# Indirect gathers over 127 partitions of a 128-partition ring

## The chip, the cores and the metric

The kernel runs on one core of one Trainium2 chip. A core has engines that run side by side and meet only at semaphores: TensorE (PE, with PEld for its weight loads), VectorE (DVE), ScalarE (ACT), GpSimd (POOL) and SyncE (SP), and sixteen DMA engines that move bytes between HBM and the on-chip memory. The metric is the device time of one execution in microseconds, lower is better.

## The reference

32 images with 77 text tokens each go through two layers. Everything is float32.

```python
h = concat([tokenize(x), txt], axis=1)             # 49 patch tokens + 77 text tokens = 126 rows of 128
h = h + causal_attention_0(layernorm(h))
h = h + moe_32_experts_top2(layernorm(h))
h = h + attention_1(layernorm(h))
h = h + product_key_memory(layernorm(h))           # the last step, below
```

The last step gathers rows of two tables. For each of the 126 tokens of an image and each of 8 heads it finds the 8 best of 128 x 128 products of keys, so 64 row numbers per token:

```python
indices = take_along_axis(all_idx, best_pos)       # (tokens, 8 heads, 8)
x = einsum('nd,nhkd->nhk', q_tok, w_down_embed[indices])
vals = gelu(x) * softmax(best_s)
out = einsum('nhk,nhkd->nd', vals, w_up_embed[indices])
```

## The kernel before

Two images make a pair; there are 16 pairs (`PAIRS`). An image has S = 126 tokens, which lie on 126 partitions. The work on a pair is cut into four pieces that run for different pairs at the same time: `a` (tokens and attention 0), `b` (experts `m0` to `m16`, attention 1, keys and best products), `e` and `x` (the gathered rows) and `z` (the end of `e`, one turn later). One turn of the main loop works on `z` of pair p-1, `e` and `x` of pair p, `b` of pair p+1 and `a` of pair p+2. Before it comes a turn with `a` alone and one with `a` and `b` (the table `START`), behind it three turns that run empty.

On each of PE, ACT and DVE the order of the pieces in a turn is written out by hand (the table `SCHEDULE`); an engine that waits in one piece holds up all pieces behind it. GpSimd and SyncE have short programs of their own.

The two tables lie side by side in HBM as `rows`, 256 floats (1 KB) per row number. The gathers of a pair are cut into 8 quarters (`NQ`, numbers 0 to 7), four for each image of the pair, of 16 gathers each (`QK`). One gather, issued by GpSimd, takes one column of `idx`, one row number per partition, and brings one row to each partition of `ring`. `ring` has four slots (`SLOTS`) of 16 rows. `idx` is set to zero once at the start on all 128 partitions and afterwards written on partitions 0 to 125 alone, so the last partitions always gather row 0, and nobody reads what they bring.

What makes whom wait around the gathers:

- GpSimd waits for `idx_ready[0]` before quarter 0 and for `idx_ready[1]` before quarter 4, and before each quarter k for `up_mm`, that is until PE has used up the slot's last tenant, four quarters earlier.
- DVE's `e_dots` of quarter k waits until all 16 gathers of the quarter have landed (`gathered`, 16 counts for each gather), then multiplies each row with the token's vector and sums (line 1177); ACT takes the tanh, DVE makes `val`, ACT builds 16 diagonal matrices (line 854) and PE multiplies them with the other half of the rows (`e_up`, line 425) and so adds them up.
- The second image's row numbers are made in the turn itself: on DVE `x_idx1` stands behind the dots of quarter 7 of the pair before (`z_dots7`), the expert steps m1 to m16 and `b_norm2`:

```python
"dve": z_dots7a z_dots7b z_values7a b_norm1 a_x a_cs b_router a_enh z_sum1 m1 e_take m2 ...
       ... m16 a_k b_norm2 x_best1a a_scoresb x_best1b x_softmax x_idx1 e_dots1a ...
       ... e_dots5b b_keys0a b_keys0b b_best0a b_best0b ... a_out e_values5a b_idx0 ...
```

- The first image's numbers for the next pair come from `b_idx0`, behind the dots of quarter 5.

Of the kernel before, what the change touches and what calls it, by code (L numbers as in the profile page):

```python
# [37 lines left out]
S = NTOK + NTXT  # L38
# [19 lines left out]
SLOTS = 4  # L58
# [108 lines left out]
def fusion_program(nc, patches, txt, packs, rows, out):  # L167
    ctx = ExitStack()
    with ctx:
        def sb(name, shape, dt=F32):  # L170
            return ctx.enter_context(nc.sbuf_tensor("s_" + name, shape, dt))
# [82 lines left out]
        idx = sb("idx", [128, 2, KPT], U32)  # L254
        ring = sb("ring", [128, SLOTS, QK, 2 * D])
# [95 lines left out]
        NQ, HQ = QUARTERS, QUARTERS // 2  # L351
# [12 lines left out]
        @block.gpsimd  # L364
        def _(pool):
            with pool.Fori(0, PAIRS) as pair:
                for k in range(NQ):
                    if k % HQ == 0:

                        pool.wait_ge(idx_ready[k // HQ].sem, idx_ready[k // HQ].at(pair, 1))  # L370
                        pool.sem_inc(passed_pool, 1)

                    pool.wait_ge(up_mm.sem, up_mm.at(pair, k - SLOTS + 1))
                    pool.sem_inc(passed_pool, 1)
                    for r in range(QK):
                        col = (k % HQ) * QK + r
                        pool.indirect_dma_start(  # L377
                            ring[:, k % SLOTS, r, :], None, rows,
                            bass.IndirectOffsetOnAxis(ap=idx[:, k // HQ, col:col + 1], axis=0),
                        ).then_inc(gathered[k % SLOTS].sem, 16)  # L380


# [983 lines left out]
```

## Time and profile before

| | us |
|---|---|
| median of the runs shown (2 runs) | 2764.24 (2762.45 to 2766.03) |
| the profiled execution, its span | 4528.4 |
| GpSimd busy in it, 2048 gathers | 1936 |
| PE / DVE / ACT busy in it | 2159 / 1851 / 1129 |

The profiled execution's time is its span from the first to the last instruction; nothing else is listed for it. It is 1764 us longer than the runs without a profiler, so the page's shares of busy time don't describe the timed runs, and each stretch has to be asked whether it was disturbed. The issue of a gather is what GpSimd's record shows; the moving of the rows happens afterwards on the DMA engines and stands under queue q0.

### The profile page before, as it was taken

The page shows a single profiled execution, that of the slowest core. Times are in us where ns is not written, and L with a number is a line of the kernel's source. Part 1 is how long each engine was busy: PE and PEld are TensorE (multiplying, and loading weights), DVE is VectorE, ACT ScalarE, POOL GpSimd, SP SyncE. Part 2 cuts the span into 40 slices and gives each one's busy share as a digit, 9 for nine tenths or more (in the row PEclk, how much of TensorE's full clock was granted, in tenths as well). Part 3 has the DMA queues.
Part 4 walks back from the last instruction along what each step waited for, and adds up shares of the span by engine and source line. Part 5 has one row for each costly group of instructions (what it writes and reads, how often), then busy time and mean ns, then how long its engine had stood idle before and what let it go on. Part 6 is the DMA issues. An engine that isn't in the chain of part 4 may idle for free.

```text
span 4528.4 us, 48146 instructions
## 1 busy us (share of the span) xinstructions
PE 2159.1 (48%) x12672; PEld 1871.0 (41%) x12672; DVE 1851.1 (41%) x10580; ACT 1129.1 (25%) x3475; POOL 1936.4 (43%) x2052
## 2 busy tenths in 40 slices
PE   7453463634536354363634635446263552734323
PEld 5343353534425344353533534335253452633323
DVE  4444343533335333454424534335353343543333
ACT  1122131221313113132221322213122241321213
POOL 0334535244443445434355253453534545344555
PEclk8666666666657666576666667667576675766566
DMA  1112212122221222212222121221211212122222
GB/s 74 52 45 60 76 54 74 46 67 69 64 68 50 67 60 73 67 48 63 59 75 74 43 73 53 67 80 49 75 48 58 80 57 76 42 65 64 75 75 76
DMA packets 108722, 287.35 MB, mean 63 GB/s; under 512 B 33728, under 2 KB 40224, under 8 KB 108192
## 3 DMA queue, kind: packets, MB, share of 16 engines
q0 software_dynamic: 98304, 268.57, 20.6%
q1 hardware_dynamic: 10144, 15.45, 1.0%
q8 instruction: 133, 2.18, 0.2%
q14 instruction: 141, 1.16, 0.1%
HBM read 281.81 MB, written 2.06 MB: 63 GB/s over the span
## 4 chain that ended last, share of the span: by engine, by line
another core or an unknown queue 36%; DVE 26%; issue 18%; PE 16%; ACT 4%; DVEq 0%; DMA 0%; SPq 0%; ACTq 0%
PE ps L425 14%; DVE s_ring L1177 6%; DVE s_i L1083 3%; DVE s_h L1042 2%; DVE s_s L1072 2%; ACT s_diag L854 2%; DVE s_bpos L1102 1%; DVE s_nmx L980 1%; DVE s_best L1097 1%; PE ps L430 1%; DVE s_ga L1184 1%; ACT s_prob L772 1%; DVE s_gb L1186 1%; DVE s_xd L1177 1%
## 5 line engine op out<-in xcount | busy, mean ns | idle before, releaser
L377 POOL DMA_INDIRECT s_ring<-rows,s_idx x2048 | 1936.2, 945 | 2575.5 <-DVE s_idx L1159 1242.2
L425 PE MATMUL ps<-s_ring,s_diag 126*126 126x128 f32 x4096 | 688.7, 336 | 514.1 <-ACT s_diag L854 264.5
L425 PEld LDWEIGHTS ps<-s_ring,s_diag 126*126 126x126 f32 x4096 | 654.3, 250 | 546.3 <-issue 272.8
L854 ACT ACTIVATE s_diag<-s_w_tok,s_val 126x126 f32<-126x126 f32 x2048 | 611.1, 389 | 91.7 <-remote 40.8
L1177 DVE CUSTOM_DVE_ANT_0 s_ring<-s_ring,ps 126x128 f32<-126x128 f32 x2048 | 454.7, 283 | 174.4 <-issue 164.5
L425 PE MATMUL ps<-s_w_moe,s_hidT 128*126 128x128 f32 x2048 | 317.9, 304 | 316.0 <-ACT s_hidT L807 198.5
L425 PEld LDWEIGHTS ps<-s_w_moe,s_hidT 128*126 128x126 f32 x2048 | 303.3, 216 | 353.0 <-ACT s_hidT L807 212.6
L425 PE MATMUL ps<-s_w_pk,s_qhT 64*126 64x128 f32 x1024 | 123.9, 416 | 580.7 <-DVE s_i L1083 367.9
L1042 DVE SCALAR_TENSOR_TENSOR s_h<-ps,s_wmoe,s_h 126x128 f32<-126x128 f32 x1024 | 288.0, 344 | 254.6 <-remote 143.9
L425 PEld LDWEIGHTS ps<-s_w_pk,s_qhT 64*126 64x126 f32 x1024 | 107.1, 308 | 600.0 <-DVE s_i L1083 377.6
L807 ACT ACTIVATE s_hidT<-ps 128x504 f32<-128x504 f32 x256 | 149.7, 589 | 787.0 <-PE ps L425 361.4
L425 PE MATMUL ps<-s_hnTB,s_w_moe 128*128 128x252 f32 x1024 | 318.4, 439 | 3.6 <-issue 3.0
L1072 DVE MAX8 s_s<-ps 126x8 f32<-126x128 f32 x512 | 104.8, 280 | 411.9 <-remote 401.7
L425 PEld LDWEIGHTS ps<-s_hnTB,s_w_moe 128*128 128x128 f32 x1024 | 206.4, 223 | 38.5 <-issue 18.9
L1177 DVE DVE_READ_ACCUMULATOR2_ANT s_xd<- 126x1 f32 x2048 | 169.0, 83 | 105.3 <-issue 105.0
L425 PE MATMUL ps<-s_w_tok,s_xT 128*49 128x12 f32 (+1 forms) x128 | 29.2, 336 | 333.8 <-ACT s_ckT L737 260.2
L838 ACT ACTIVATE s_ez<-s_ez 126x64 f32<-126x64 f32 x32 | 8.2, 256 | 653.7 <-DVE s_ez L1140 629.2
L425 PE MATMUL ps<-s_vA,s_probT 126*126 126x17 f32 x1024 | 161.5, 306 | 18.4 <-issue 17.2
L987 DVE RECIPROCAL s_rden<-ps 126x16 f32<-126x16 f32 x32 | 8.2, 257 | 393.6 <-remote 368.6
L425 PEld LDWEIGHTS ps<-s_vA,s_probT 126*126 126x126 f32 x1024 | 159.8, 248 | 21.8 <-issue 18.8
L425 PE MATMUL ps<-s_kT,s_qT 32*126 32x126 f32 x1024 | 98.3, 361 | 147.6 <-issue 146.5
L425 PEld LDWEIGHTS ps<-s_w_tok,s_xT 128*49 128x49 f32 x128 | 14.1, 182 | 354.5 <-ACT s_ckT L737 266.5
(134 smaller groups left out, 2508.7 us busy)
## 6 DMA issues: line engine op xcount, KB each, us to landing
s_ring<-rows,s_idx POOLq DMA_INDIRECT x2048
s_patches<-patches SPq DMA_DIRECT2D x16, 294.0 KB
s_w_moe<-pack_moe SPq DMA_DIRECT2D x1, 4128.0 KB, 15.7
out<-s_y SPq DMA_DIRECT2D x32, 63.0 KB
s_h<-txt SPq DMA_DIRECT2D x16, 77.0 KB
s_w_pk<-pack_pk SPq DMA_DIRECT2D x1, 1032.0 KB, 18.3
s_w_at<-pack_at SPq DMA_DIRECT2D x1, 777.5 KB, 6.3
s_w_tok<-pack_tok SPq DMA_DIRECT2D x1, 742.0 KB, 4.4
```

The costliest lines, as they stand in the source:

```text
L377: pool.indirect_dma_start(ring[:, k % SLOTS, r, :], None, rows, bass.IndirectOffsetOnAxis(ap=idx[:, k // HQ, col:col + 1], axis=0),).then_ ...
L425: return pe.matmul(out_, lhsT, rhs, start=start, stop=stop)
L430: last = pe.transpose(ps[0:src.shape[2], b, j * rows_:(j + 1) * rows_], src[:, j, :], ident[0:rows_, 0:rows_])
L772: last = act.activation(prob[:, g, :], ps[0:S, g // HB, (g % HB) * S:(g % HB + 1) * S], ACT.Exp, bias=nmx[n][:, g:g + 1])
L807: act.activation(hidT[:, n % 2, :, :, :].rearrange("p e j s -> p (e j s)"), bank(HID_BANKS[n % 2], 128, EG * 2 * S), ACT.Relu).then_inc(hi ...
L854: last = act.activation(diag[:, k % 2, r, :], ident[0:S, 0:S], ACT.Copy, scale=val[:, k % 2, r:r + 1])
L980: dve.tensor_reduce(nmx[n][:, q * HEADS:(q + 1) * HEADS], ps[0:S, 2 * q:2 * q + 2, 0:HB * S].rearrange("p b (h s) -> p b h s", s=S), AXX, ...
L1042: dve.scalar_tensor_tensor(h1[:, j, :], ps[0:S, m % 2, col:col + D], wmoe[:, j, e:e + 1], h1[:, j, :], ALU.mult, ALU.add).then_inc(c.sem, 1)
L1072: dve.max(s8[:, j, h, half, :], scores).then_inc(c.sem, 1)
L1083: last = dve.max_index(i8[:, j, h, half, :], s8[:, j, h, half, :], scores)
L1097: dve.max(best[:, j * PH + h, :], sums[:, h, :, :].rearrange("p a b -> p (a b)")).then_inc(c.sem, 1)
L1177: dve.tensor_tensor_reduce(out=row, in0=row, in1=qcur[:, k // HQ, :], scale=1.0, scalar=0.0, op0=ALU.mult, op1=ALU.add, accum_out=xd[:, b, ...
```

## The change

The gather's two operands are cut from 128 to 127 partitions (S + 1 is 127). Partition 127 no longer gets a row; partition 126 still gets row 0. The size of `ring` and `idx`, the number of gathers, the waits, the counts of the semaphores and the order of the instructions on every engine stay as they are.

```diff
                     for r in range(QK):
                         col = (k % HQ) * QK + r
                         pool.indirect_dma_start(
-                            ring[:, k % SLOTS, r, :], None, rows,
-                            bass.IndirectOffsetOnAxis(ap=idx[:, k // HQ, col:col + 1], axis=0),
+                            ring[0:S + 1, k % SLOTS, r, :], None, rows,
+                            bass.IndirectOffsetOnAxis(ap=idx[0:S + 1, k // HQ, col:col + 1], axis=0),
                         ).then_inc(gathered[k % SLOTS].sem, 16)
```

## Rows read from the trace of the kernel before

**Rows 1.** The page's part 1: busy time, share of the span, instructions.
```profile
span 4528.4 us, 48146 instructions
PE 2159.1 (48%) x12672; PEld 1871.0 (41%) x12672; DVE 1851.1 (41%) x10580; ACT 1129.1 (25%) x3475; POOL 1936.4 (43%) x2052
```

**Rows 2.** GpSimd's timeline: first gathers, thirty in a row, the last (start, us).
```profile
173.09 1.08 POOL L377 DMA_INDIRECT s_ring<-rows,s_idx  x1 [172.64 <-issue]
174.48 0.95 POOL L377 DMA_INDIRECT s_ring<-rows,s_idx  x1 [0.30 <-issue]
...
2150.26 0.94 POOL L377 DMA_INDIRECT s_ring<-rows,s_idx  x1 [1.51 <-issue]
2151.51 0.98 POOL L377 DMA_INDIRECT s_ring<-rows,s_idx  x1 [0.30 <-issue]
...
2187.81 0.94 POOL L377 DMA_INDIRECT s_ring<-rows,s_idx  x1 [0.30 <-issue]
...
4511.20 0.95 POOL L377 DMA_INDIRECT s_ring<-rows,s_idx  x1 [0.30 <-issue]
```

**Rows 3.** Busy time of each engine in a stretch ahead of the gathers, and a turn.
```profile
90.00:173.00 83.00, 61.36 (x441) 52.65 (x440) 47.33 (x200) 25.87 (x69) 0.00 (x0) 0.83 0.02 5
...
1850.00:2130.00 280.00, 132.80 (x782) 116.62 (x781) 115.74 (x661) 69.91 (x217) 119.91 (x127) 0.64 0.21 62
```

**Rows 4.** Timeline inside that turn: DVE and PE's weight loads.
```profile
2010.55 0.08 DVE L1177 DVE_READ_ACCUMULATOR2_ANT s_xd<- 126x1 f32 x1 [1.12 <-issue]
2010.56 0.28 PEld L425 LDWEIGHTS ps<-s_ring,s_diag 126*126 126x126 f32 x1 [2.50 <-issue]
```

**Rows 5.** The gathers' line: duration (min/median/max), what GpSimd waited for, who waited.
```profile
L377 POOL DMA_INDIRECT s_ring<-rows,s_idx x2048: 940/946/1081, 173.1 to 4511.2; - x187
its engine sat idle before it (us, times) until:
  DVE s_idx L1159: 1242.2, 31
...
  PE ps L425: 458.1, 41
...
who waited for it (us, times):
  DVE s_ring L1177: 2.5, 1
```

**Rows 6.** DMA in the 2 us around one gather: 40 slices, packets, queue.
```profile
GB/s 0 0 0 0 0 0 0 0 0 0 0 0 0 0 0 0 0 0 410 164 82 246 164 0 246 573 246 328 82 82 0 0 0 0 0 0 0 0 0 0
DMA packets 48, 0.13 MB, mean 66 GB/s; under 512 B 16, under 2 KB 16, under 8 KB 48
...
q0 software_dynamic: 48, 0.13, 22.2%
```

**Rows 7.** The page's part 3: packets, MB, share of 16 engines' span.
```profile
q0 software_dynamic: 98304, 268.57, 20.6%
```

**Rows 8.** DVE's timeline at the end of the program.
```profile
4514.14 0.29 DVE L1177 CUSTOM_DVE_ANT_0 s_ring<-s_ring,ps 126x128 f32<-126x128 f32 x1 [2.50 <-DMA s_ring<-rows,s_idx]
...
4518.76 0.17 DVE L1200 SCALAR_TENSOR_TENSOR s_val<-s_gv,s_wcur 126x16 f32<-126x16 f32 x1
```

**Rows 9.** DVE's timeline ahead of the gathers: b_norm1, b_norm2, maxima, b_best0a, b_idx0.
```profile
66.78 0.49 DVE L900 BATCH_NORM_STATS2 s_stats<-s_h 126x6 f32<-126x128 f32 x2
...
117.51 0.60 DVE L920 TENSOR_SCALAR s_hnB<-s_h,s_mv,s_rs 126x128 f32<-126x128 f32 x2
...
119.32 2.32 DVE L980 TENSOR_REDUCE s_nmx<-ps 126x8 f32<-126x1008 f32 x2 [1.21 <-PE ps L425]
...
163.74 0.67 DVE L1091 TENSOR_TENSOR s_sums<-s_s 126x512 f32<-126x512 f32 x1
...
171.79 0.20 DVE L1159 CAST s_idx<-s_idxf 126x64 uint32<-126x64 f32 x1
```

## The prediction

> **What bounds the kernel now.** I began with the two totals, since they don't agree: the profiled execution spans 4528.4 us [rows 1], the timed runs have a median of 2764.24 us. So the first question is what the profiler disturbs. Ahead of the first gather, at 173.09 us [rows 2], the engines run without holes: in the last 83 us of that stretch PE is busy 61 us, with no gather yet [rows 3]. In a turn of the main loop, 280 us long, the same engines show holes in which they wait for nothing that is recorded: 1.12 us ahead of a DVE instruction of 0.08 us, 2.50 us ahead of a weight load [rows 4]. GpSimd has no such holes between gathers. Thirty gathers in a row start 36.30 us apart from first to last (2151.51 to 2187.81), which is 1.2517 us a gather, 0.945 of it busy and 0.30 between two [rows 2, 5]. In the profile, then, everything is drawn out but GpSimd, and GpSimd waits 1242 us for row numbers and 458 us for PE [rows 5]. Those waits belong to the profiled execution, and I don't count with them.
>
> For the timed runs I use what is undisturbed. A pair needs 128 gathers, 128 x 1.2517 = 160.2 us, and about once per pair a gap of 1.51 us in place of 0.30 [rows 2], so 161.4. Sixteen pairs are 2583 us. Ahead of them lie 173.09 us, behind the last one 4528.4 - 4511.2 - 1.25 = 16 us [rows 1, 2]. The sum is 2772 us, against a measured 2764: 0.3% off. That leaves no room for waits of GpSimd: **in the timed runs the issue of gathers is the bound**, from the first to the last, and the time is 2048 times the price of one gather plus some 190 us. A tenth of a microsecond per gather is 205 us. It could be a coincidence: if a gather costs less without a profiler, another chain must fill the turn to the same 161 us. I give that little weight, because a turn without gathers takes only from 66.78 to 171.99 us, 105 us [rows 9], and the work on gathered rows (8 quarters at 4.8 us on DVE [rows 8], partly in holes) doesn't add 56 us to it.
>
> **The change part by part.** Nothing moves: each engine has the same instructions in the same order, and GpSimd's 2048 gathers have 127 rows in place of 128. Two things can change, the price of issuing a gather and the time until its rows have landed.
>
> *Price, the rows.* If all of the busy 0.945 us went by rows, a row less would save 0.945 / 128 = 7.4 ns, in 2048 gathers 15.1 us; if it were fixed, nothing. I take the middle, 7.5 us, all of it on the path that sets the end, since GpSimd's issue is that path.
>
> *Price, the shape.* No row shows a gather of another shape; all 2048 lie between 940 and 1081 ns [rows 5]. A gather of 128 rows makes 48 packets, 16 of them under 512 B [rows 6], which reads as two packets of four rows and one signal for each of 16 engines; 128 divides evenly, 127 doesn't divide at all. The price could fall (one list to fill instead of sixteen) or rise (leftovers). The nearest row that bounds a rise is the costliest gather, 1081 ns, 135 more than the median. For a fall there is no row but the 0.945 itself; a third of it, 0.3 us, is what I let the range reach to. I take zero for the forecast, the value next to all but a few of the 2048 records, and keep both ends.
>
> *Landing.* Around one gather the engines' share is 22.2% of 16 engines in 2 us, that is 7.1 us of engine time, and bytes move for about 12 slices of 0.05 us, 0.6 us, at up to 573 GB/s [rows 6]: many engines at once, about 0.45 us each. Over the whole run it is 20.6% x 16 x 4528.4 / 2048 = 7.3 us a gather [rows 7], so that gather is typical. If the 127 rows stay spread over the engines, landing takes as long as before. If they all go to one engine, they take 7.1 us there, 6.7 more. Where this lies on the path: DVE waits for a gather once in the profile, at the very end [rows 5, 8], for the last gather of all: issued at 4511.20, read at 4514.14, 2.9 us later. There the 6.7 us would be paid in full, once. I take half, 3.4, for the forecast.
>
> The Trainium skill has a rule on this, on the page "DMA: Bandwidth & Descriptors", section "Why a DMA increments its semaphore by 16 and not by 1": the number of engines is the largest up to 16 that divides the number of partitions, with 127 named as a case of one engine, though some direct copies are excepted and keep 16. For 128 the trace agrees (16 small packets, many engines at once); for 127 no row shows it. By the rule the landing term is 6.7 and the forecast 2763, by an even spread it is 0 and the forecast 2757.
>
> *What hides the landing elsewhere.* The place where a late landing could hold GpSimd is the start of quarter 4, which waits for the second image's row numbers. Between the last gather of quarter 7 and the first of the next pair's quarter 4 GpSimd issues 64 gathers, 64 x 1.2517 + 1.25 = 81.4 us. In that time quarter 7 must land (2.9 us) and DVE must go from `z_dots7` to `x_idx1`: two quarters' dots and values (7 and 0) at 4.8 us [rows 8], 66.78 to 118.1 from b_norm1 to b_norm2 (51.3 us with the experts' steps between), 2.3 us of maxima, and 163.74 to 171.99 (8.3 us) from the sums to the row numbers [rows 9]: 71.5 us, say 72. So 75 of 81.4 us are used and some 6.5 us are free, about as much as one engine would take away. Nothing is charged for it in the forecast; what it costs if the cover is gone is a rival. All other edits (the row of partition 127 that nobody reads, 1 KB in 128 less to move) are free, since the DMA engines are used to a fifth [rows 7].
>
> *Sum:* 2764.2 - 7.5 + 3.4 = **2760 us**; with the bounds of these terms (0 to -15.1, 0 to +6.7) and up to 20 us of late row numbers, 2749 to 2790. Against the profiled execution itself the same change gives about 4528 + 3, but there the profiler's holes decide, and a second profile can differ from the first by more than that.
>
> **The rivals.**
> *The gather gets cheaper to issue.* For it: the bound is the issue, and 16 engines' lists are prepared for one gather. Against it: no row shows what a list costs, and the signals of all 16 engines may stay. If the price falls by d, GpSimd needs 128 x (1.252 - d) + 1.2 per pair, but then the loop over quarter 7 and the row numbers bounds the turn: 64 x (1.252 - d) + 1.25 + 9.6 (landing on one engine) + 72. With d = 0.1 these are 148.6 and 156.6 us, so 4.8 us less per pair, 2687 us; with 0.2 it is 2585, with 0.3 it is 2482. I take **2600**.
>
> *The gather gets dearer to issue.* The place is the same, the busy part of each of 2048 records. With the costliest record's 1081 ns everywhere it would be 2048 x 0.135 = 276 us more, 3037; with 0.08 us it is **2924**. It passes 2% from 0.03 us. For it: a count that splits evenly may have a quicker way than one that doesn't; against it: the record shows nothing of that.
>
> *Slower by the wait for row numbers.* Price unchanged, all rows of a gather on one engine, landing 6.7 us later, and the free time ahead of quarter 4 less than I add up. Every microsecond missing there is paid 16 times: it passes 2% (2819 us) when the free time is under 3 us, and reaches 2760 + 16 x 6.7 = **2867** when there is none. Against it: 6.5 us by the rows, and that the measured time leaves no wait today; for it: the 72 us leave out what PE and ACT add to a full turn. The rule of the page cited above gives this case if consecutive gathers take consecutive engines, as the section says of gathers issued by GpSimd.
>
> *All gathers on the same engine.* 2048 x 7.1 us = 14.5 ms, the engine's time being the bound. Against it: nothing in the kernel picks an engine, and 16 engines serve now.
>
> *The change does nothing at all to the engines' shares* (8 rows each and 7 on the last): 2749 to 2764, which is within the forecast.
>
> **How the numbers follow.** Forecast 0.36, cheaper 0.34, dearer 0.17, late row numbers 0.09, one engine for all 0.04. Of the cheaper case I leave 0.01 within 2% (2709 to 2820 us, about what a measurement of this kernel tells from no change), so faster 0.33, same 0.37, slower 0.30. The time is that of the forecast. The range takes in the cheaper case down to d = 0.3, 2470 with rounding room, and the dearer one up to 3060; outside lie one engine for all, a rise beyond any record and a fall beyond a third, under 2 in 10. The forecast's own range is 2749 to 2790.
>
> **What would show each step.** The start-to-start distance of gathers in an undisturbed row: 1.25 us if I am right, and its change times 2048 (or times 1024 if the loop over row numbers takes over) is the change in time. The last gather's distance from issue to DVE's read: 2.9 us if the rows stay spread, about 9.6 on one engine. In the 2 us around a gather: all bytes in 0.6 us, or a thin stream of 7 us at a sixteenth of the rate. I am wrong if the price per gather moves at all by more than 0.03 us: the forecast rests on it staying, and on GpSimd being the bound, which the 2772 against 2764 supports but the profile doesn't show directly.

## The result, and the profile after

The changed kernel takes 7902.11 us (median; 7900.66 to 7903.56) against 2764.24: a ratio of 2.857 (95% interval 2.853 to 2.862). The forecast was 2760, 4 us less than before, with a range from 2470 to 3060. The change cost 5138 us, so the sign was wrong as well as the size.

The page of the changed kernel, parts 1, 3 and 5 (the line of the gathers and the one that waits for them), to be held against [rows 1, 5, 7]:

```profile
span 7898.9 us, 48146 instructions
PE 2094.4 (27%) x12672; PEld 1849.9 (23%) x12672; DVE 2007.0 (25%) x10580; ACT 1129.9 (14%) x3475; POOL 5224.3 (66%) x2052
...
q0 software_dynamic: 1081344, 282.08, 18.1%
...
L377 POOL DMA_INDIRECT s_ring<-rows,s_idx x2048 | 5224.1, 2551 | 2652.1 <-issue 2652.1
L1177 DVE CUSTOM_DVE_ANT_0 s_ring<-s_ring,ps 126x128 f32<-126x128 f32 x2048 | 440.8, 282 | 5376.0 <-DMA s_ring<-rows,s_idx 5373.2
```

A gather keeps GpSimd busy 2551 ns in the mean in place of 945. All idle time of GpSimd is "issue": no engine holds it up, neither with row numbers nor with PE. DVE waits 5373 us for rows. And the queue's packets have grown elevenfold, from 98304 to 1081344, for one row fewer in 128. GpSimd's timeline at the first quarter [rows 2 are those of before]:

```profile
174.10 2.69 POOL L377 DMA_INDIRECT s_ring<-rows,s_idx  x1 [173.65 <-issue]
177.10 2.55 POOL L377 DMA_INDIRECT s_ring<-rows,s_idx  x1 [0.30 <-issue]
...
191.36 2.55 POOL L377 DMA_INDIRECT s_ring<-rows,s_idx  x1 [0.30 <-issue]
201.39 2.55 POOL L377 DMA_INDIRECT s_ring<-rows,s_idx  x1 [7.48 <-issue]
```

Two things are new: 2.85 us from start to start where it was 1.25, and a gap of 7.5 us ahead of the eighth gather. Such a gap comes 256 times, always ahead of gathers 7 and 14 of a quarter (counted from 0). The ledger: busy (2548 - 946 ns, the medians) x 2048 = 3281 us; idle 2652.1 - 173.65 is 2478 us, of which 2047 usual gaps of 0.305 are 624, so 1854 us in long gaps; the end, from the last gather's start to the span's end, 24.8 us in place of 17.2. Together 5143 us, against 5138 measured.

The DMA engines in the first 12 us of gathers (40 slices of 0.3 us; those of [rows 6] are 0.05 us):

```profile
GB/s 0 0 0 0 0 0 0 0 0 0 0 15 20 4 32 18 32 28 27 27 27 45 18 45 59 59 57 55 82 38 30 47 45 58 45 59 56 41 41 27
```

In place of a burst of 0.6 us at up to 573 GB/s the first gather's rows arrive in a thin stream of some 23 GB/s (slices 11 to 20, counted from 0), and the rate steps up as the streams of the following gathers overlap. That is what one engine for one gather looks like.

Packets say what the other engines get. Call what one engine is given to do for one gather its list, and one row to move an entry of it. Packets by size, before and after:

```profile
DMA packets 108722, 287.35 MB, mean 63 GB/s; under 512 B 33728, under 2 KB 40224, under 8 KB 108192
DMA packets 1091762, 300.85 MB, mean 38 GB/s; under 512 B 1016768, under 2 KB 1023264, under 8 KB 1091232
```

1081344 / 2048 = 528 a gather: 16 signals and 16 x 32 packets. 127 rows make 32 packets of up to four rows, and the large packets (2 to 8 KB) are as many as before, 67968 of all queues. All the growth, 480 packets a gather or 15 x 32, is under 512 B. So each of 16 engines has a list of 127 entries, on one engine rows of 1 KB, on the fifteen others something small. The bytes tell its size: 282.08 MB less 127 x 1024 B x 2048 (266.34) leave 15.74 MB, over 15 x 127 x 2048 entries and 16 x 2048 signals 4 B each.

### The profile page after: what moved, and what is told of

Read it like the earlier page. It is cut to its first block, busy times and chain, and to the rows that moved or that the text cites. A ratio compares the mean times of both kernels' runs of the same rounds, so it can differ in the third digit from the quotient of the medians.

```text
span 7898.9 us, 48146 instructions
## 1 busy us (share of the span) xinstructions
PE 2094.4 (27%) x12672; PEld 1849.9 (23%) x12672; DVE 2007.0 (25%) x10580; ACT 1129.9 (14%) x3475; POOL 5224.3 (66%) x2052
## 3 DMA queue, kind: packets, MB, share of 16 engines
q0 software_dynamic: 1081344, 282.08, 18.1%
## 4 chain that ended last, share of the span: by engine, by line
POOL 63%; issue 35%; PE 1%; DVE 1%; ACT 0%; DMA 0%; POOLq 0%; SPq 0%; DVEq 0%; ACTq 0%
POOL s_ring L377 63%; PE ps L425 1%; DMA s_ring<-rows,s_idx 0%; DVE s_h L1042 0%; PE ps L557 0%; DMA s_w_at<-pack_at 0%; ACT s_prob L772 0%; PE ps L430 0%; DVE s_i L1083 0%; DVE s_stats L900 0%; DVE s_ring L1177 0%; DVE s_s L1072 0%; DVE s_rs L917 0%; DVE s_rs L915 0%; DVE s_rs L913 0%
## 5 line engine op out<-in xcount | busy, mean ns | idle before, releaser
L377 POOL DMA_INDIRECT s_ring<-rows,s_idx x2048 | 5224.1, 2551 | 2652.1 <-issue 2652.1
L425 PE MATMUL ps<-s_ring,s_diag 126*126 126x128 f32 x4096 | 715.6, 352 | 2179.8 <-ACT s_diag L854 2179.8
L425 PEld LDWEIGHTS ps<-s_ring,s_diag 126*126 126x126 f32 x4096 | 691.5, 267 | 2199.4 <-ACT s_diag L854 2194.6
L844 ACT ACTIVATE s_gt<-s_gu 126x16 f32<-126x16 f32 x128 | 29.2, 228 | 4243.2 <-DVE s_gu L1189 4243.2
L557 PE MATMUL ps<-s_w_tok,s_prob 126*126 126x126 f32 x512 | 123.5, 405 | 839.6 <-ACT s_prob L772 839.6
L425 PE MATMUL ps<-s_w_pk,s_qhT 64*126 64x128 f32 x1024 | 100.1, 358 | 802.3 <-DVE s_i L1083 801.5
L557 PEld LDWEIGHTS ps<-s_w_tok,s_prob 126*126 126x126 f32 x512 | 89.9, 208 | 873.5 <-ACT s_prob L772 869.6
L425 PEld LDWEIGHTS ps<-s_w_pk,s_qhT 64*126 64x126 f32 x1024 | 87.3, 255 | 815.8 <-DVE s_i L1083 810.0
L772 ACT ACTIVATE s_prob<-ps,s_nmx 126x126 f32<-126x126 f32 x512 | 135.1, 414 | 889.5 <-DVE s_nmx L980 889.5
L430 PE MATMUL ps<-s_w_tok,s_hnB 126*128 126x126 f32 x64 | 17.9, 372 | 788.5 <-DVE s_hnB L920 788.3
```

Source lines behind the costliest of these rows:

```text
L377: pool.indirect_dma_start(ring[0:S + 1, k % SLOTS, r, :], None, rows, bass.IndirectOffsetOnAxis(ap=idx[0:S + 1, k // HQ, col:col + 1], axi ...
L425: return pe.matmul(out_, lhsT, rhs, start=start, stop=stop)
L430: last = pe.transpose(ps[0:src.shape[2], b, j * rows_:(j + 1) * rows_], src[:, j, :], ident[0:rows_, 0:rows_])
L557: last = pe.transpose(ps[0:S, b, h * S:(h + 1) * S], prob[:, b * HB + h, :], ident[0:S, 0:S])
L772: last = act.activation(prob[:, g, :], ps[0:S, g // HB, (g % HB) * S:(g % HB + 1) * S], ACT.Exp, bias=nmx[n][:, g:g + 1])
L844: act.activation(gt[:, k % 2, :], gu[:, k % 2, :], ACT.Tanh).then_inc(gt_sb.sem, 1)
```

## The experiments

The theory that came out of this: the rows are split evenly over the largest number of engines up to 16 that divides the count, the other engines' lists are filled up to the same length, and GpSimd's price goes by the length of one list. The split is the rule that the prediction cited (the Trainium skill, page "DMA: Bandwidth & Descriptors", section "Why a DMA increments its semaphore by 16 and not by 1"). By this split the counts 128, 126, 125, 122, 120, 113, 112 and 106 use 16, 14, 5, 2, 15, 1, 16 and 2 engines, so the count of partitions is the one size to turn.

**126 partitions**, all that is needed; nothing is left out.

```diff
-ring[:, k % SLOTS, r, :] ... idx[:, k // HQ, col:col + 1]
+ring[0:S, k % SLOTS, r, :] ... idx[0:S, k // HQ, col:col + 1]
```

> The gathers take 126 partitions (S), all that the tokens need. Theory (lists): the rows of a gather are split evenly over the largest number of engines up to 16 that divides the count, and each of the 16 engines gets a list as long as the longest (filled up with 4-byte entries, as the profile of 127 shows: 15 engines x 127 entries); the price of a gather goes by the length of one list. 126 = 14 x 9, so a list of 9 rows and a signal where 128 has 8: busy 945 + 13.5 = 958 ns, start to start 1.265 us, time 2764 + 28 = 2790 us, and no long thin stream (landing about as for 128). Rival (multiple of 16): any count that 16 does not divide goes to one engine, as 127 does: 2.55 us busy, about 7900 us. Rival (rows): the price goes by rows: 126/128, about 2735 us.

Measured: 2874.64 us, ratio 1.040 (1.038 to 1.041). Not 7900, and not faster. The line of the gathers (duration min/median/max) says 997 ns, 39 more than the theory gave:

```profile
L377 POOL DMA_INDIRECT s_ring<-rows,s_idx x2048: 993/997/1661, 172.5 to 2853.4; - x187
```

**112, 120 and 122 partitions**, with the ring zeroed at the start. The edits differ in the count alone:

```diff
+pool.memset(ring[:, :, :, :], 0.0).then_inc(ring_zero, 1)
+pool.wait_ge(ring_zero, 1)
 with pool.Fori(0, PAIRS) as pair:
...
+ring[0:112, k % SLOTS, r, :] ... idx[0:112, k // HQ, col:col + 1]     # 120, 122
```

> The gathers take 112 partitions = 16 x 7; tokens 112 to 125 get no rows (the ring is set to zero once at the start), so their outputs are left out. Theory (lists): list of 7 rows and a signal, busy 945 - 13.5 = 932 ns, time about 2764 - 28 = 2736 us. Rival (rows): the busy part goes by rows, 945 x 112/128 = 827 ns: GpSimd alone would allow 2520 us, the loop over quarter 7 and the row numbers would end it near 2620.

> The gathers take 120 partitions = 15 x 8; tokens 120 to 125 get no rows (ring set to zero once), their outputs are left out. Theory (lists): 15 engines with 8 rows, the sixteenth filled up: the same list as for 128, busy 945 ns, time 2764 us within 0.5%. Rival (multiple of 16): 2.4 to 2.55 us busy, over 7000 us. Rival (rows): 886 ns, about 2645 us.

> The gathers take 122 partitions = 2 x 61; tokens 122 to 125 get no rows (ring set to zero once), their outputs are left out. Theory (lists): two engines with 61 rows, fourteen filled up with 61 entries of 4 bytes each: busy 945 + 53 x 13.5 = 1659 ns, start to start 1.96 us, landing about half of what 127 shows, and the long gap that 127 shows twice in 16 gathers comes about every 16 gathers and is shorter (4 to 5 us): 2048 x 1.96 + 128 x 4.5 + 190 = about 4780 us. Rival (one engine for all counts that 16 does not divide): busy 2.48 us, long gaps twice in 16 gathers, about 7600 us. Rival (an odd list is what costs, not its length): near 7900 or near 2764, not between.

Measured: 2746.98 us for 112 (ratio 0.993, 0.991 to 0.995), 2851.37 for 120 (1.031, 1.029 to 1.033), 4904.31 for 122 (1.773, 1.770 to 1.777). The gathers' line with 112:

```profile
L380 POOL DMA_INDIRECT s_ring<-rows,s_idx x2048: 929/934/1415, 178.9 to 2727.4; - x187
```

With 120:

```profile
L380 POOL DMA_INDIRECT s_ring<-rows,s_idx x2048: 980/984/1502, 177.4 to 2829.9; - x187
```

With 122:

```profile
L380 POOL DMA_INDIRECT s_ring<-rows,s_idx x2048: 1664/1669/2319, 177.6 to 4884.0; - x187
```

Both rivals fall: 16 rows fewer save 12 ns (by rows it would be 118), and counts that 16 doesn't divide lie between. On all 16 engines a row more in a list costs 12 ns (934 to 946). 120 has the same eight rows a list as 128 and costs 38 ns more: a step for not using all 16 engines, which the theory had not and whose cause stays open. From there on the slope holds: 984, 997, 1669 and, for the change, 2548 ns at 8, 9, 61 and 127 rows a list, 13.1 ns a row. Since all 16 lists are equally long, the runs don't tell one list's length from the sum of all. Packets agree with the split: with 122 a gather makes 272, which is 16 signals and 16 lists of 61 entries in 16 packets. Their sizes show the number of engines with rows: 61 rows are 15 packets of four and one single row of 1 KB, and there are 4096 packets of that size more than before, two a gather; with 126 (nine rows a list) there are 28672 more, fourteen a gather.

With 122 the long gap comes every 16 gathers and lasts 5.4 us in the median. Its cause was still open.

**The control: 128 partitions with the ring zeroed.**

> 128 partitions as before; the ring is set to zero once by GpSimd at the start, as in the runs with 112, 120, 122 and 125 partitions. Control for those runs: nothing is left out. Both theories: the zeroing is done long before the first gather at 173 us, so 2764 us within 0.3%; with an undisturbed profile the gathers come 1.25 us apart almost without waits for row numbers.

Measured: 2767.44 us, ratio 1.001 (1.000 to 1.002). This profile is undisturbed, its span 2767.6 us, and shows what the drawn-out profile of before could not [rows 5]:

```profile
L380 POOL DMA_INDIRECT s_ring<-rows,s_idx x2048: 942/946/1338, 179.9 to 2749.5; - x187
its engine sat idle before it (us, times) until:
  issue: 782.4, 2024
  DVE s_idx L1162: 4.3, 14
  PE ps L428: 3.0, 10
who waited for it (us, times):
  DVE s_ring L1180: 373.3, 50
```

GpSimd waits 7 us in all for other engines, in 24 gaps of the usual 0.30, where the profile of before had 1700. It is the bound.

**125 and 106 partitions**, edits as above with these counts.

> The gathers take 125 partitions = 5 x 25; token 125 gets no rows (ring set to zero once), its output is left out. Theory (lists): price by the rows of the longest list: from 120, 126, 122 and 127 partitions (8, 9, 61 and 127 rows a list: 984, 997, 1669, 2548 ns) 13.1 ns a row, so 984 + 17 x 13.1 = 1207 ns. The long gap is a wait for room in the lists, some thousand entries: 26 entries a gather, so about every 39 gathers, each about as long as a gather takes to land (3 to 4 us): 2048 x 1.512 + 52 x 3.5 + 190 = 3470 us. Rival (the gap comes by position, every 16 gathers): 128 x 3.5, 3730 us, and gaps 16 gathers apart.

> The gathers take 106 partitions = 2 x 53; tokens 106 to 125 get no rows (ring set to zero once), their outputs are left out. Theory (lists): 984 + 45 x 13.1 = 1575 ns; 54 entries a gather, so a long gap every 18 gathers (972 entries; 122 partitions: 16 x 62 = 992), walking through the quarters, about 4.7 us each: 2048 x 1.88 + 114 x 4.7 + 190 = 4575 us. Rival (the gap stands at fixed places of a quarter): every 16 gathers at the same place, as with 122. The time alone (4640) would hardly tell them apart, the distance does.

Measured: 3317.43 us (ratio 1.200, 1.197 to 1.202) and 4174.16 us (1.510, 1.507 to 1.513). The prices are 1211 and 1562 ns, 4 above and 13 below the line. The gaps are another matter. With 125 there is none at all, neither every 39 nor every 16 gathers. With 106 they come every 16, as the rival had it, but first ahead of gather 18, and they last 1.4 us in the median, not 4.7. GpSimd's timeline with 106 around the first and the second:

```profile
214.99 1.57 POOL L380 DMA_INDIRECT s_ring<-rows,s_idx  x1 [1.47 <-issue]
...
246.04 1.56 POOL L380 DMA_INDIRECT s_ring<-rows,s_idx  x1 [1.47 <-issue]
```

Both theories of the gap fell, and these two runs gave a third: the lists hold about a thousand entries and are freed group by group, a group being gathers in a row that signal one semaphore (a quarter at most). With 106, 18 gathers of 54 entries fill them (972); GpSimd then waits until the last gather of quarter 0 has landed, which is three gathers old and nearly there. With 122, 16 gathers (992) fill them and the last one is fresh: 5.4 us. With 125 (26 entries) 39 gathers fit, and quarter 0 has long landed. With 127 seven fit (896): 7, 14, then the two left over are freed at no cost, and 7 more. (A list's signal counts as an entry here.)

The times of the signals in the traces show the release. In each of the 256 gaps with 127, GpSimd starts its next gather 0.605 us after the sixteenth signal of the gather just before. With 106 it starts 0.71 us after the last signal of the gather three back, the last of its quarter, while the two newer ones are still on their way. With 113 and 122 it is 0.62 and 0.72 us after the last signal of the gather just before.

**Half of the bytes.** 127 partitions, rows of 512 B.

```diff
+ring[0:127, k % SLOTS, r, 0:D], None, rows.rearrange("r (t d) -> (r t) d", t=2),
```

> 127 partitions as changed, but each gather brings 512 B a row in place of 1 KB (the table read as twice as many rows of half the length; the other half of the ring is zero), so the gathered values and all outputs are wrong: what stays is 127 entries a list with half the bytes. Theory (the price is making lists, the long gap is a wait until the gathers in flight have landed): busy stays 2548 ns, landing falls from 7.9 to some 5 us, the gaps, two in 16 gathers, from 7.5 to about 4.9 us: 7902 - 256 x 2.6 = 7230 us. Rival (the price is waiting for the one engine's bytes): busy falls too, toward 1.5 to 2 us, under 6500 us. Rival (the gap is a fixed cost of starting the lists over): gaps stay 7.5 us, 7890 us.

Measured: 7327.47 us (ratio 2.650, 2.645 to 2.655). Busy stays at 2548 ns, so the price is not the wait for bytes; and since eight rows now share a packet and a gather makes 272 in place of 528, it isn't the packets either. The gaps shrink from a median of 7.5 to 5.3 us, and the last gather, from issue to DVE's read, from 9.6 to 7.5. The gap is a wait for landing. By the packets, a gather's last row arrives 6.9 us after the start of its issue in place of 9.2 (medians), which is the same 2.2 us. The time is 97 us above the 7230 expected, since the gaps were to shrink by 2.6. (The 7.9 us of landing in that expectation counts signals, and those that the next gather's other lists send early are counted with them.)

**Signals in groups of four.** All of the change, with the semaphores split.

```diff
-).then_inc(gathered[k % SLOTS].sem, 16)
+).then_inc(gathered[k % SLOTS][r // 4].sem, 16)
...
-dve.wait_ge(gathered[k % SLOTS].sem, gathered[k % SLOTS].at(pair, 16 * QK * (k // SLOTS + 1)))
+for g in gathered[k % SLOTS]:
+    dve.wait_ge(g.sem, g.at(pair, 16 * 4 * (k // SLOTS + 1)))
...                                # DVE's other wait on `gathered` likewise
```

> 127 partitions as changed, all rows kept; the 16 gathers of a quarter now signal four semaphores, four gathers each, in place of one, and DVE waits for all four. Theory (room freed by groups: the lists hold about a thousand entries, 7 gathers of 128; when they are full GpSimd waits until the oldest group of gathers that share a semaphore without a break has landed, and frees that group): the oldest four have landed long before the eighth gather (last of them issued 11.4 us earlier, landing 9.6 us from issue to read), so the long gaps vanish; 174 + 2048 x 2.853 + 25 = 6040 us, busy unchanged at 2548 ns. Rival (room freed at quarters, where GpSimd waits for PE, or everything in flight must land): gaps of 7.5 us twice in 16 gathers stay, 7900 us.

Measured: 6046.98 us (ratio 2.186, 2.183 to 2.190), 7 us from the theory. GpSimd's timeline at the place where the changed kernel had its first gap:

```profile
190.59 2.55 POOL L377 DMA_INDIRECT s_ring<-rows,s_idx  x1 [0.30 <-issue]
193.45 2.55 POOL L377 DMA_INDIRECT s_ring<-rows,s_idx  x1 [0.30 <-issue]
196.30 2.55 POOL L377 DMA_INDIRECT s_ring<-rows,s_idx  x1 [0.30 <-issue]
```

No gap. The 1855 us between 7902 and 6047 are the long gaps, 1854 in the ledger; the remaining 3283 us are the price, 3281 in the ledger.

**113 and 16 partitions**, edits as above with these counts.

> The gathers take 113 partitions, another prime; tokens 113 to 125 get no rows (ring set to zero once), their outputs are left out. Theory (one engine, lists of 113 rows and a signal on all 16): busy 984 + 105 x 13.1 = 2360 ns; 8 gathers (912 entries) fill the lists, a ninth would make 1026, so a long gap every 8 gathers of some 6.6 us: 190 + 2048 x 2.67 + 256 x 6.6 = 7350 us. Rival (the room is less, as 7 x 128 = 896 in the run with 127 may show): 7 gathers and then 9, as with 127.

> The gathers take 16 partitions, one row a list; tokens 16 to 125 get no rows (ring set to zero once), their outputs are left out. Theory (lists): the price is 934 ns at 7 rows a list and 946 at 8, so 12 a row and 860 ns at one row: nearly all of the price of 128 rows is fixed. GpSimd start to start 1.165 us, 2576 us; with the loop over quarter 7 and the row numbers near 2600. Rival (price by rows, 128 rows in 946 ns): 120 ns and some fixed part, GpSimd far from the bound, 2300 us or less.

Measured: 7462.84 us (ratio 2.698, 2.693 to 2.704) and 2610.83 us (0.944, 0.942 to 0.946). With 113 the price is 2362 ns and the gaps come every 8 gathers, all 255 of them, of 7.3 us each, 7.0 beyond the usual 0.3; the theory gave 6.6, which is most of the 113 us above its 7350. So the room lies between 8 x 114 = 912 and 9 x 114 = 1026 entries, and the runs with 106 (972 fit, 1026 don't) and 122 (992 fit, 1054 don't) narrow it to 992 to 1023, if a signal counts as an entry. With 127, 8 x 128 = 1024 are one too many. With one row a list the gather still costs 847 ns:

```profile
L380 POOL DMA_INDIRECT s_ring<-rows,s_idx x2048: 841/847/1398, 180.1 to 2596.6; - x187
```

No run beats 2764 us with all rows there: of the counts that hold 126 tokens, 128 is the cheapest.

## Why the prediction was wrong, step by step

**The bound: right.** The sum of 2772 us from the undisturbed pieces of a drawn-out profile named GpSimd's issue, and the control shows it directly. One term of it was an artefact: the gap of 1.51 us once per pair [rows 2] is absent from the undisturbed profile (two gaps, 1.3 us in all); without it the sum is 2753, so that it came within 0.3% was partly chance. A price of 0.1 us per gather is worth about 205 us, as said; the change's 1.6 us cost 3281.

**Price, the rows: within its bounds, too small to matter.** The bounds were 0 and 7.4 ns for each row of the gather. With 16 engines in use, 16 rows fewer, one off each list, save 12 ns, which is 0.75 a row. But 127 takes no row off a list, it makes the list sixteen times as long.

**Price, the shape: the step that failed.** The forecast put zero, and the range ended where the costliest of 2048 records did, 1081 ns [rows 5]. Those 2048 records are of one shape, so their spread bounds noise and says nothing of another shape. The Trainium skill's rule, cited under the landing (page "DMA: Bandwidth & Descriptors", section "Why a DMA increments its semaphore by 16 and not by 1"), named the other shape for 127. What the prediction took from it was the landing alone: that one engine moves the rows. It did not ask what GpSimd prepares for the fifteen other engines, and took one list in place of sixteen as a reason for a cheaper gather (the cheaper rival, chance 0.34). The runs show sixteen lists of 127 entries. The dearer rival had the place and the sign, but its price was 135 ns at most where 1602 were measured.

**Room in the lists: not in the prediction at all.** A third of the loss, 1854 us, is GpSimd waiting for its own gathers to land so that the lists have room. No row of before shows it, and the control with 8 rows a list has no such gap.

**Landing: the mechanism right, the place wrong.** One engine carries a gather, and the next gather's rows come on another, since the streams overlap and their rates add up. From issue to DVE's read the last gather takes 9.6 us (7874.07 to 7883.69), the number that was forecast for one engine, partly by luck, since 1.6 of it is the longer issue: from the issue's end it is 7.1 us against 2.0, 5.1 more and not 6.7. The landing was charged once, at the end; in fact it also sets the long gaps.

**Late row numbers and one engine for all: neither came.** GpSimd never waits for row numbers in the changed kernel, which fits its own slower pace; and consecutive gathers do spread over the engines.

## What to carry to other kernels

In these runs an indirect gather on 16 engines has a mostly fixed price: 847 ns of 946 are left with one row a list in place of eight. Beyond that it goes by the longest list that its partition count makes, not by its rows; so pad the count to a multiple of 16, as the kernel before did with two partitions that nobody reads, and keep it so when GpSimd's issue is the bound.

When a change alters a size that hardware or software may factor, records of one size bound nothing: the range has to take in what the new size's factors would do to every count that the issuing engine works through.

## What the runs showed that I had not expected

- A gather on fewer than 16 engines fills the lists of the others to the same length: 528 packets a gather with 127 rows, 48 with 128. Price by rows a list: 847 (1), 934 (7), 946 ns (8) on 16 engines; 984 (8), 997 (9), 1211 (25), 1562 (53), 1669 (61), 2362 (113), 2548 ns (127) on fewer.
- The lists hold 992 to 1023 entries, a signal counted as one. When they are full GpSimd waits for the oldest run of gathers that signal one semaphore; splitting the signal in four took 1855 us off a kernel with 127 partitions. That the group goes by the semaphore is shown by that run, which changed nothing else but DVE's waits; how GpSimd keeps the group was not looked at.
- The profile of before was drawn out to 4528 us while the same program with the ring zeroed profiled at 2767.6 us. GpSimd's pace between gathers was the same in both, 0.946 busy and 0.30 between.
